# Reordered attention steps and changed hand-overs between the phases of a one-core attention and mixture-of-experts kernel

### Which function is being tuned?

```python
q, k = phi(apply_rope(x1 @ Wq)), phi(apply_rope(x1 @ Wk))   # x1 = rmsnorm(x); phi = elu + 1
v, g = x1 @ Wv, sigmoid(x1 @ Wg)
for each chunk of 64 rows:                                  # linear attention, 16 heads of 16
    S += k.T @ v;  Z += k.sum()
    out = g * (q @ S) / (q @ Z + 1e-6)
x = x + out @ Wo
x = x + moe(rmsnorm(x))         # 8 experts of 1024 units, gelu, top 2, capacity
x = layernorm(x0 + x)           # x0 is the input of the kernel
y = x + ffn_moe(layernorm(x))   # 8 experts of 1024 units, silu(g) * u, top 2, capacity
out = layernorm(y)
```

### What was edited?

In attention GpSimd's bias add `xb` moves ahead of its rope product and waits for phi of the current tile; VectorE makes its rope product `ra` ahead of the second mask. The begin has 8 warm-up matmuls in place of 16, an early load of ScalarE's function table, and earlier pieces for the extended output weights. The last unit of each expert phase makes its second layer one row tile after the other, and each is scattered by itself. The fold of the layer norm's scale into the second router's weights is made in the first routing, with its scaling on ScalarE. The fillers ahead of the phase between go from 26 to 20, and the 4 at its start go. In the final phase GpSimd writes half of the rows.

```diff
-WARM = 16
+WARM = 8
 # attention, GpSimd: between og and the rope product rb (before: behind r2)
+                if (n := at(-1)) is not None:
+                    after(pool, s_x1, n - 1)
+                    pool.wait_ge(s_phi, min(n + 2, NT))
+                    nc.gpsimd.tensor_tensor(xb[:, n % 2, 0:D], X[:, n, :], bo[:, :], ALU.add).then_inc(s_xb, 1)
...
 # attention, ScalarE: begin
+            act.wait_ge(s_cst, 3)
+            nc.scalar.activation(warm[:, :], less1[:, :], ACT.Exp)
...
+            squares(0)
             turned(0)
...
 # attention, ScalarE: woT is evicted at t == -1 (before: at t == 0),
 # bor and wo's last columns first in t == 0 (before: last); VectorE: bob at t == -1
 # attention, VectorE
                 if (n := at(2)) is not None and n:
                     turned(n)
-                if (n := at(0)) is not None:
-                    mask(n, 1)
                 if (n := at(1)) is not None:
                     dve.wait_ge(s_qk, n + 1)
                     V.tensor_tensor(ra, qk, cs, ALU.mult)
...
+                if (n := at(0)) is not None:
+                    mask(n, 1)
+                if (n := at(1)) is not None:
                     dve.wait_ge(s_rb, 2 * n + 2)
                     V.scalar_tensor_tensor(out=rot, in0=ra, scalar=1.0, in1=rb, op0=ALU.add, op1=ALU.add)
...
 # attention, TensorE: behind turn(n) (before: behind the gate's projection)
+                if t == 0:
+                    extend_weights()
...
 # first routing: wrg, beta on ScalarE, ones on GpSimd, six matmul calls, fold (before: in the phase between)
 # experts, GpSimd
-                pool.wait_ge(s_yb, UT * (u + 2))
-                add_rows(u)
+                if u == UNITS - 1:
+                    add_rows(u, each=True)
+                else:
+                    pool.wait_ge(s_yb, UT * (u + 2))
+                    add_rows(u)
 # experts, TensorE: second layer
+                else:
                     for j in range(UT):
+                        for f in range(NF):
+                            ins = second(f, j)
+                        ins.then_inc(s_y, 1)
...
-                keep_busy(nc, bank[7], ws[0], 26)
+                keep_busy(nc, bank[7], ws[0], 20)
 # phase between, TensorE
-            keep_busy(nc, bank[7], ws0, 4)
 # final phase
-                for r in range(G):
+                for r in range(0, G, 2):
                     nc.scalar.activation(xo[:, g * G + r, :], X[:, g * G + r, :], ACT.Identity, scale=rs[:, g, r:r + 1],
                                          bias=nb[:, g, r:r + 1]).then_inc(s_xo, 1)
+        @block.gpsimd
+        def _(pool):
+            for g in range(GROUPS):
+                pool.wait_ge(s_nb, g + 1)
+                for r in range(1, G, 2):
+                    nc.gpsimd.tensor_scalar(xo[:, g * G + r, :], X[:, g * G + r, :], rs[:, g, r:r + 1], nb[:, g, r:r + 1],
+                                            ALU.mult, ALU.add).then_inc(s_xp, 1)
```

More of the change, by code:

```diff
@@ L152, in attention_phase @@
         less1 = sb("less1", [P, 1])
+        warm = sb("warm", [P, 1])
         junk = sb("junk", [P, 2, 2, D])
@@ L291, in step @@
                                             ALU.mult).then_inc(s_og, 1)
+                if (n := at(-1)) is not None:
+                    after(pool, s_x1, n - 1)
+                    pool.wait_ge(s_phi, min(n + 2, NT))
+                    nc.gpsimd.tensor_tensor(xb[:, n % 2, 0:D], X[:, n, :], bo[:, :], ALU.add).then_inc(s_xb, 1)
+                    if n == 0:
+                        pool.wait_ge(s_wxe, 1)
+                    pool.wait_ge(s_lx, n + 1)
+                    nc.gpsimd.tensor_tensor(xb[:, n % 2, D:DX], lx[:, n % 2, :], bor[:, :], ALU.add).then_inc(s_xbx, 1)
                 if (n := at(1)) is not None:
@@ L302, in step @@
                     nc.gpsimd.tensor_tensor(r2[:, n - 1:n + 1], ssq2[:, n - 1:n + 1], mhalf[:, 0:2], ALU.pow).then_inc(s_r2, 1)
[L303 to L310, removed]
                 if (n := at(5)) is not None:
@@ L335, in turned, with squares @@
                 nc.scalar.activation(xT[:, n % 2, 0, :, :], tx_ps, ACT.Copy).then_inc(s_xT, 1)
+            def squares(n):
+                loaded(act, n)
+                after(act, s_ssq1, n - 1)
+                nc.scalar.activation(junk[:, 0, n % 2, :], X[:, n, :], ACT.Square, scale=float(D) ** -0.5,
+                                     accum_out=ssq1[:, n:n + 1]).then_inc(s_ssq1, 1)
+            act.wait_ge(s_cst, 3)
+            nc.scalar.activation(warm[:, :], less1[:, :], ACT.Exp)
             act.wait_ge(l_cols, 16)
@@ L350, in step @@
                 if t == 0:
-                    act.wait_ge(s_wt, 1)
-                    nc.scalar.activation(woT[:, :, :], b_to[:, :].rearrange("p (m d) -> p m d", m=KD), ACT.Copy).then_inc(s_wte, 1)
+                    act.wait_ge(s_wx, 1)
+                    nc.scalar.activation(bor[:, :], b_num[:, KD * E:KD * E + E], ACT.Copy).then_inc(s_wxe, 1)
+                    nc.scalar.activation(wo[:, :, D:DX], b_num[:, 0:KD * E].rearrange("p (k e) -> p k e", k=KD), ACT.Copy).then_inc(s_wxe, 1)
                 if (n := at(-2)) is not None:
@@ L368, in step @@
                     nc.scalar.activation(lx[:, n % 2, :], b_pg[:, D:DX], ACT.Copy).then_inc(s_lx, 1)
[L369 to L373, removed]
+                if t == -1:
+                    act.wait_ge(s_wt, 1)
+                    nc.scalar.activation(woT[:, :, :], b_to[:, :].rearrange("p (m d) -> p m d", m=KD), ACT.Copy).then_inc(s_wte, 1)
+                if (n := at(5)) is not None and n:
+                    squares(n)
                 if (n := at(-1)) is not None:
@@ L401, in step @@
                         nc.scalar.activation(vz[rows, n % 2, c, :, 0:P], vf[rows, :, :], ACT.Copy).then_inc(s_vz, 1)
[L402 to L405, removed]
             run_tiles(act, step)
@@ L445, in step @@
                 if t == 0:
-                    dve.wait_ge(l_id, 16)
-                    for m in range(KD):
-                        V.tensor_scalar(bob[:, m, :], ident, 0.0, cols[:, 2 * KD + m:2 * KD + m + 1], ALU.mult, ALU.add).then_inc(s_bob, 1)
                     dve.wait_ge(l_cst, 16)
@@ L494, in step @@
                                     qk[:, :].rearrange("p (h d) -> p h d", d=HALF), cs, ALU.mult).then_inc(s_ra, 1)
+                if t == -1:
+                    dve.wait_ge(l_id, 16)
+                    for m in range(KD):
+                        V.tensor_scalar(bob[:, m, :], ident, 0.0, cols[:, 2 * KD + m:2 * KD + m + 1], ALU.mult, ALU.add).then_inc(s_bob, 1)
+                if (n := at(0)) is not None:
+                    mask(n, 1)
+                if (n := at(1)) is not None:
                     dve.wait_ge(s_rb, 2 * n + 2)
@@ L596, in step @@
                     turn_weights()
-                if t == 0:
-                    extend_weights()
                 if (n := at(0)) is not None:
@@ L786, in place, with routing_phase @@
         nc.tensor.matmul(bank[2][:, P:P + SC], self.cst[:, C_DIF:C_DIF + P], self.steps[:, :], start=True, stop=True).then_inc(self.s_f, 1)
-def routing_phase(nc, bank, io, X, kept, LG, IDX, cst, bias, used):
+def routing_phase(nc, bank, io, X, kept, LG, IDX, cst, small, wrg, fold, used):
     with ExitStack() as ctx:
-        R = Routing(nc, bank, ctx, io, "R1", True, LG, IDX, cst, bias)
+        R = Routing(nc, bank, ctx, io, "R1", True, LG, IDX, cst, small["rbias"])
+        wr2, scb = small["wr2"], small["sc_ffn"]
+        beta = ctx.enter_context(nc.sbuf_tensor("R1_beta", [P, KD, P], F32))
+        ones = ctx.enter_context(nc.sbuf_tensor("R1_one", [P, P], F32))
+        s_one, s_beta, s_fps, s_fold = [ctx.enter_context(nc.semaphore(f"R1_{k}")) for k in ("one", "beta", "fps", "fold")]
         block = ctx.enter_context(nc.Block(no_gpsimd_drain=True))
@@ L799, in _ @@
         def _(pool):
+            nc.gpsimd.memset(ones[:, :], 1.0).then_inc(s_one, 1)
             add_plain(nc, pool, io, X, kept, NT // 8 - 1)
@@ L805, in _ @@
         def _(act):
+            for k in range(KD):
+                nc.scalar.activation(wrg[:, k, :], wr2[:, k, :], ACT.Copy, scale=scb[:, k:k + 1]).then_inc(s_beta, 1)
+                nc.scalar.activation(beta[:, k, :], cst[:, C_ID:C_ID + P], ACT.Identity, scale=0.0,
+                                     bias=scb[:, KD + k:KD + k + 1]).then_inc(s_beta, 1)
+            act.wait_ge(s_fps, 1)
+            nc.scalar.activation(fold[:, :, :], bank[5][:, 0:2 * E].rearrange("p (a e) -> p a e", a=2), ACT.Copy).then_inc(s_fold, 1)
             R.rows(act)
@@ L813, in _ @@
         def _(pe):
+            pe.wait_ge(s_beta, 2 * KD)
+            pe.wait_ge(s_one, 1)
+            for k in range(KD):
+                nc.tensor.matmul(bank[5][:, 0:E], beta[:, k, :], wr2[:, k, :], start=(k == 0), stop=(k == KD - 1))
+            for k in range(KD):
+                ins = nc.tensor.matmul(bank[5][:, E:2 * E], ones[:, :], wrg[:, k, :], start=(k == 0), stop=(k == KD - 1))
+            ins.then_inc(s_fps, 1)
```

(76 more changed lines are left out.)

### What did one profiled run look like?

The page is one execution under the profiler, slowest core; times in us unless marked ns, Lnnn a source line. Parts: engine busy times, 40 slices in busy tenths (PEclk is TensorE's granted clock), DMA queues, the critical chain, the costliest instruction groups (busy, mean ns, idle before and its releaser), DMA issues. The chain is left out here.

```text
span 1586.3 us, 36285 instructions
## 1 busy us (share of the span) xinstructions
PE 1481.5 (93%) x11781; PEld 1435.1 (90%) x11781; DVE 1032.5 (65%) x2893; ACT 744.9 (47%) x1773; POOL 735.8 (46%) x735
## 2 busy tenths in 40 slices
PE   8999985799999999999967999999999999999992
PEld 7777774799999999999866999999999999999992
DVE  5998887567667667667484656565655665566454
ACT  4666654355455455455353434343343434343335
POOL 3667650466566566565322443443344434433420
PEclk9999995799999999999967999999999999999996
DMA  7121222333433443442512231323123131411126
GB/s 251 42 67 37 63 67 47 116 94 47 100 93 47 99 94 49 97 124 44 160 67 103 31 116 27 107 33 106 33 57 83 33 106 27 113 34 27 28 28 217
DMA packets 64548, 123.47 MB, mean 78 GB/s; under 512 B 14304, under 2 KB 52832, under 8 KB 61792
## 3 DMA queue, kind: packets, MB, share of 16 engines
q0 software_dynamic: 36416, 46.58, 17.9%
q1 hardware_dynamic: 28064, 76.07, 13.3%
HBM read 79.71 MB, written 42.90 MB: 77 GB/s over the span
## 5 line engine op out<-in xcount | busy, mean ns | idle before, releaser
L917 POOL DMA_INDIRECT acc<-ysb,IDX x160 | 258.6, 1616 | 133.9 <-ACT ysb L1011 65.1
L1048 DVE TENSOR_TENSOR E_hraw<-E_sg,bank 128x256 f32<-128x256 f32 x320 | 134.5, 420 | 285.9 <-ACT E_sg L984 285.9
L912 POOL DMA_INDIRECT E_mg<-meta,IDX x160 | 151.3, 946 | 338.2 <-DVE E_gate L1032 312.6
L1101 PE MATMUL bank<-E_xT,ws 128*128 128x256 f32 x960 | 272.0, 283 | 5.0 <-DVE E_xT L1023 5.0
L1102 PE MATMUL bank<-E_xT,ws 128*128 128x256 f32 x960 | 271.5, 283 | 0.0
L1103 PE MATMUL bank<-E_xT,ws 128*128 128x256 f32 x960 | 271.4, 283 | 0.0
L1059 DVE TENSOR_TENSOR E_hT<-E_hraw,E_hT 128x256 fp32r<-128x256 f32 x640 | 258.8, 414 | 0.0
L984 ACT ACTIVATE E_sg<-bank 128x256 f32<-128x256 f32 x320 | 121.5, 384 | 256.7 <-PE bank L1103 254.3
L1055 DVE CAST E_hT<-E_hraw 128x256 fp32r<-128x256 f32 x640 | 201.9, 315 | 58.8 <-ACT E_hraw L987 51.5
L1101 PEld LDWEIGHTS bank<-E_xT,ws 128*128 128x128 f32 x960 | 182.9, 191 | 5.8 <-issue 5.8
L1101 PE MATMUL bank<-ws,E_hT 128*128 128x256 f32 x640 | 183.9, 287 | 0.0
(11 more groups left out here) (206 smaller groups left out, 3998.4 us busy)
## 6 DMA issues: line engine op xcount, KB each, us to landing
wraw<-in_w_ffn SPq DMA_DIRECT2D x8, 3072.0 KB, 10.6
wraw<-in_w_moe SPq DMA_DIRECT2D x8, 2048.0 KB, 7.8
X<-acc SPq DMA_DIRECT2D x16, 512.0 KB, 5.1
acc<-x SPq DMA_DIRECT2D x32, 128.0 KB, 1.7
xn<-xn SPq DMA_DIRECT2D x32, 128.0 KB, 1.7
acc<-X POOLq DMA_DIRECT2D x4, 1024.0 KB, 8.5
acc<-X SPq DMA_DIRECT2D x8, 512.0 KB, 2.6
out<-C_xo SPq DMA_DIRECT2D x8, 512.0 KB, 3.6
```

What stands on the lines that cost most here:

```text
L912: nc.gpsimd.indirect_dma_start(out=mg[:, j, :], out_offset=None, in_=meta_dram, in_offset=at_slots(u, j)).then_inc(s_gm, 16)
L917: nc.gpsimd.indirect_dma_start(out=acc_dram, out_offset=at_slots(u, j), in_=ysb[:, j, :], in_offset=None, compute_op=ALU.add).then_inc(s_y ...
L1048: V.tensor_tensor(hraw[:, f % RING, :], sg[:, f % RING, :], bank[f % RING][:, UW:2 * UW], ALU.mult).then_inc(s_hm, 1)
L1101: nc.tensor.matmul(out, wh, mh, start=first, stop=False)
```

### How fast was the old version?

| what | value |
|---|---|
| median of three runs | 1589.09 us |
| the profiled execution: its own time, its span | 1588.1 us, 1586.3 us |
| mean granted TensorE clock | 0.956 |
| TensorE busy | 1481.5 us, 93% of the span |
| VectorE busy | 1032.5 us, 65% |
| ScalarE busy | 744.9 us, 47% |
| GpSimd busy | 735.8 us, 46% |
| attention and begin | to about 249 us of the span |
| the phase between | from about 773 us |
| the final phase | from about 1558 us |

### What happened to the run time?

Change in run time: -1.7%.

The kernel after takes 1562.41 us (median of 4 runs, 1560.66 to 1564.81) against 1589.77 us for the kernel before on the same chip. The ratio is 0.983, with a 95% interval of 0.981 to 0.985: 1.7% shorter, clear of the spread of the runs. The profiled execution took 1560.66 us, with a span of 1558.6 us against 1586.3.

The account below looks back on a forecast made before the run. In attention TensorE (18.98 of 20 us busy) and VectorE (18.00) were taken as nearly full. Attention 10, begin 2, hand-over 4.5 and end with final phase 4.5 sum to 21 us: 1589 to 1568 us, range 1558 to 1580.

Parts of the forecast that it names:

- The begin: Start of attention: TensorE's first read of the state no longer waits 1.79 us for the extended weights; 2 us.
- the final phase: Last rows: ScalarE's last eight rows, 4.02 us, are halved with GpSimd; 2 us, no more as output stores may set the pace.
- the hand-over: First hand-over: fold and fillers leave TensorE's queue, so its transposes begin about 4.5 us earlier; 4.5 us.
- the last scatter: End: the last scatter starts with its own row tile, not behind two evictions and the other scatter; 2.4 us.
- the steady tiles: Attention, 29 row tiles of about 6.85 us each: about 0.35 us gained per tile, 10 us in all.
- The gap: Attention: VectorE's idle 0.56 us ahead of the second mask is filled by its rope product; VectorE could gain 0.6 us per tile.
- the cap: Attention: TensorE has only about 0.35 us of idle per tile to give, limiting the gain to 10 us.
- the stretch: Attention: VectorE's rope product, 1.03 us, is lengthened by GpSimd work beside it; none of this was counted as won.
- The danger named: Hand-over without fillers: TensorE at clock 0.5 costs some 15 us, attention's gain is lost; about 1595 us; slower 0.04.

### Why the time came out below the forecast

**The main cause.** The two orders in attention, GpSimd's bias add xb ahead of its rope product and VectorE's rope product ra ahead of the second mask, are most of it. The kernel before with these two orders alone took 1574.32 us against 1590.82: 16.5 of the 27 to 28 us. In the traces 12.8 us are 29 steady tiles that fell from 6.92 to 6.48 us each, and 3.3 us the drain of the last two tiles. The rest of the change gave 4.7 us at the hand-over to the phase between, 2.3 at the last scatter and 1.4 in the final phase (3.62 less 2.25 that the stores gave back). Against the forecast of 21 us, the drain, which it left out, is 3.3 us of the difference and the steady tiles 2.8; the begin gave 1.3 less in this profile.

**Attention: right in what goes and in what caps it, too small in size.** The forecast was that VectorE's idle 0.56 us ahead of the second mask goes, and that TensorE's idle time, "only about 0.35 us of idle to give" per tile, caps the gain: 10 us. The gap did go, but a tile gained 0.44 us. Two terms were mis-sized.

First, the cap. It was taken from the shown idle time, 0.33 us ahead of phi's transposes. From the start of the transposes of x to the start of those of phi it is 0.71 us before (61.45 to 62.16) and 0.22 us after (65.77 to 65.99), so that wait was worth 0.49 us. The Trainium skill says in "Perfetto Trace Analysis", section "Tensor Engine Instruction (MATMUL, LD_WEIGHTS)", that TensorE's end time is computed, not observed; these two intervals agree with it, since the shown idle time was 0.16 us short of what went. Over the 29 steady tiles the mean of this distance fell from 0.77 to 0.22 us. A part of that went back: from the state read to the output projection, the mean rose from 0.62 to 0.79 us (58.44 to 59.06 before, 62.65 to 63.39 after, in the tiles shown). The state read needs the second mask, and this mask now comes behind ra; with VectorE's order put back the distance was 0.62 again. The other eight groups of TensorE in a tile kept their distances to within 0.04 us. So -0.55, +0.17 and some -0.06 make the 0.44 us.

By these distances the new tile is paced by TensorE's queue, with one way over VectorE's first mask between the two state products. TensorE no longer waits for phi: in the tile shown phi ends at 65.61 and its transposes start at 65.99, right behind those of x. With two of the six matmuls of the v projection taken out, which lie beside that mask, the tile stayed at 6.48 us and TensorE waited for the mask. Work of TensorE elsewhere in the tile was not shortened, so that it sets the pace is read from the trace and not shown by a run.

Second, the stretch. Nothing was counted for it, since ra would still run beside GpSimd's other rope product. For ra that was right: its mean over the steady tiles even rose, from 0.85 us (in about half of the tiles before it took only 0.68) to 1.15. But the other two of VectorE's steps with two SBUF inputs became shorter: phi from 1.10 to 0.73 us, and the sum of the rope products (rot) from 0.92 to 0.69. The three together fell from 2.87 to 2.57 us. Phi took 1.09 us beside GpSimd's og and takes 0.68 us after, in the tiles shown: x1 now waits for the output projection, so phi comes when og is nearly done. The masks, which read PSUM, kept their 0.44 us in every order. The Trainium skill has this in "SBUF — State Buffer", section "Who interferes with whom": a VectorE instruction with two inputs in SBUF contends with a GpSimd instruction that reads SBUF, one with at most one such input and outside the 2-port modes does not. Both halves agree with the trace here.

Gap and stretch are not two gains that add. With xb's move alone a tile took 6.57 us, with VectorE's order alone 6.55, with both 6.48. Each alone wins 0.35 or 0.37 of 0.44 us, and both at the same place: TensorE's distance from the transposes of x to those of phi, 0.77 us before, is 0.44 and 0.37 with one of them. xb's move does it by shorter steps (ra, rot and phi take 2.48 us in place of 2.87, and the gap stays), VectorE's order by filling the gap (the steps still take 2.60).

**The drain: not in the forecast.** The granted clock in the last two tiles was 0.50 before and 1.00 after, and the output projection's four matmuls took 2.13 and 1.16 us. This came with the orders: with them alone the drain took 8.23 us, as in the kernel after, against 11.56 before. With xb's move alone it took 9.84, with VectorE's order alone 8.57. The gain is not safe against small shifts. With 16 warm-ups in place of 8 the clock there fell to 0.64 and the drain took 9.48 us, with two matmuls less in the v projection it fell to 0.52 and the drain took 9.47. Why the clock falls in the one and not in the other stays open.

**The begin: the wait went, the gain is not steady.** The forecast was 2 us, since TensorE's wait of 1.79 us for the extended weights goes. The wait went, but the first x1 came 0.74 us earlier in one profile of the kernel after and 2.07 in another; in three kernels with the same begin and another attention or v projection it came 1.82 us earlier, and 0.25 and 0.51 later. What was left out is the clock. From 17 to 23 us the granted clock is 0.50 in the first profile, where the kernel before has 1.00. Two stretches of the kernel after, then the same two before:

```profile
17.00:20.00 3.00, 3.00 (x15) 2.70 (x13) 2.53 (x6) 1.44 (x3) 0.31 (x1) 0.50 1.10 347
20.00:23.00 3.00, 3.00 (x13) 2.77 (x14) 0.80 (x2) 1.78 (x8) 1.40 (x2) 0.50 1.14 366
```

```profile
17.00:20.00 3.00, 0.98 (x8) 0.63 (x6) 2.75 (x7) 2.06 (x5) 0.14 (x1) 1.00 1.10 348
20.00:23.00 3.00, 3.00 (x26) 2.93 (x25) 2.10 (x5) 1.42 (x6) 1.41 (x2) 1.00 1.18 381
```

With 16 warm-ups in place of 8 the clock stayed at 1.00, and from the first qk to the first x1 it took 15.84 us, in the one execution there is. In the five profiles with 8 it took 17.26 to 19.40, the longest two of them at 0.50 from 17 to 26 us; the kernel before took 18.87. So at full clock this way is 3.0 us shorter than before, and in the profiles with stretches at a lower clock 1.4 to 3.6 us longer than that. TensorE was busy in all of these stretches in the first profile, so the clock is the likely reason; it was not changed by itself.

**The hand-over and the last scatter: right.** 4.5 us were forecast for the hand-over, where the fold, ten fillers and the wait of 1.32 us for the fold's inputs left TensorE's queue, and 4.73 came; 2.4 us for the scatter that follows its own row tile, and 2.29 came.

**The final phase: right in kind.** Of two engines 2 us were forecast, and no more because the stores may then set the pace. The rows ended 3.62 us earlier and the stores, at 382 GB/s in place of 273, gave 2.25 back: 1.4 us. The last eight rows, which the forecast counted, gave 1.97 of the 3.62: ScalarE's part of them takes 2.05 us in place of 4.02. Another 1.19 lies in the four groups ahead of them, which ScalarE began every 2.15 us before and every 1.85 after, with half of their rows on GpSimd. The first groups also go in another order in the kernel after; no run separates that.

**What was no part of the change.** The second expert phase was 2.36 us shorter in the profile after than in the one before. In another profile of the same kernel it was as long as before (704.16 us against 704.01), and with the orders alone as short (701.67), so it can't be called a gain. Without it the terms of this profile come to 25.3 us and not to 27.7.

**The danger named: the opposite happened.** The strongest way to a slower kernel was a clock of 0.5 at the hand-over without its fillers, with attention's gain taken back by a stretched ra, at about 1595 us (its own terms, 15 and 10 us on top of 1568, make 1593). The granted clock there was 0.69 in the kernel before, where TensorE had waited 1.32 us for the fold's inputs, and 1.00 after, where it waited 0.42 us behind the fillers. It was 1.00 there in all six profiles that have the new hand-over. Ra did get longer, by 0.30 us, but the tile became shorter.

### What carries over to other kernels?

Where two engines are both about 90% busy, measure a wait of TensorE from start to start against a tile without it, over all tiles, before capping a gain by the idle time shown: here 0.33 us were shown in a tile where 0.49 went. Adding up the start-to-start distances of one engine's groups tells where a tile's time went. Work taken out of one place tells only about that place, if another way beside it is as long. A step reading two SBUF operands beside GpSimd work has a price (0.68 us at the shortest, mostly 0.8 to 1.3 beside it), and it can be won by moving either neighbour; filling the wait that stood ahead of it as well pays for much of the same time again. Before work or warm-ups are taken off TensorE at a begin or a drain, read the granted clock of those few microseconds, in more than one execution: here a lower clock came with 1.4 to 3.6 us more at the begin, and 1.2 us more in a drain with the same orders.

### What did the runs show of the hardware?

With the new order of two steps TensorE's granted clock was 1.00 instead of 0.50 in a drain of 8 to 12 us, and a change of the warm-ups 200 us earlier came with 0.64 there. The same begin with 8 warm-ups had some microseconds at a lower clock in each of five profiles, and its first x1 came at 31.24 to 33.82 us. An expert phase of 702 to 704 us varied by 2.5 us between two profiles of one kernel, while the steady attention tile and the drain repeated to 0.01 us. VectorE steps of 128x512 with two SBUF inputs took 0.68 us at the shortest, also beside a GpSimd step of only 128x4, and up to 2.16 beside GpSimd steps of 128x256; masks with one input in PSUM kept 0.44.
